# Moving the scaled triangles of the axis stages behind each third of a chunk

## The chip, the cores and the metric

The kernel runs on one core of a Trainium2 chip. The metric is the device time of one execution in microseconds (us), the median of several runs. Five instruction queues work side by side: PE (TensorE, matrix products into PSUM), DVE (VectorE, elementwise work and scans), ACT (ScalarE, functions of one input with a scale and a bias), POOL (GpSimd, elementwise work in SBUF, and here the issue of accumulating DMAs) and SP (SyncE, the other DMAs). They wait for each other through semaphores that are written out by hand.

## The reference

Four layers follow each other: a convolution with a Mamba block, a layer with two Mamba-like scans along the two axes of the image, a filter layer and a second Mamba block. The change lies in the second one. Its selective scan has 96 states for each of 192 channels, in sequences of 64 steps, and is not computed step by step but with cumulative sums:

```python
dA = jnp.einsum('bld,dn->bldn', delta, A)
dB_u = jnp.einsum('bld,bld,bln->bldn', delta, u, B)
c = ...                                  # suffix sums of dA along the sequence
c = jnp.exp(jnp.minimum(c, 15.0))
x = jnp.cumsum(dB_u * c, axis=1) / (c + 1e-06)
y = jnp.einsum('bldn,bln->bld', x, C)
return y + u * D
```

For each state n the kernel therefore needs c, the product of c with delta u and with B, a cumulative sum of it along the sequence, and the product of that sum with 1/(c + 1e-6) (the "ratio") and with C, added up over n.

## The kernel before, in words

`phase_axis` runs twice, for the vertical and for the horizontal scan; its tensors carry the prefix h_ in the first and w_ in the second. One body (index T, 64 bodies a stage) treats 128 positions of two image halves. The 96 states of each half stand in pairs, so a body has 96 pairs P = 0 to 95, each with two states, and 12 chunks of eight pairs. Bodies 1 to 60 are turns of a loop with six bodies each; the others are written out.

What happens to a pair P of chunk ch = P // 8:

- PE makes the exponents of a chunk in three groups j = 0, 1, 2 (`fill`, L1679 to L1690), each in two halves b. They go to the four banks of `pe_e`, two banks a group, so a group may only be filled when the ratio of the group two before it has been read (`s_r`).
- ACT reads each group twice: `c_group` (L1368 to L1375) makes a third of c into `cbuf`, `r_group` (L1392 to L1398) a third of the ratio into `rbuf`. `cbuf` and `rbuf` hold two chunks, so the first c of a chunk waits until the last sum of the chunk before last is done (`s_z`), the first ratio until VectorE has used that chunk (`s_wd`).
- `product` multiplies c with delta u. VectorE does it (L1189, L1195) for five of eight pairs, GpSimd (`OTHER`, L1531) for those with P % 8 in 3, 5, 7, some eight pairs ahead. Both wait for all three thirds of c (`s_c` at 3 ch + 3).
- PE's `sums` (L1692 to L1709) multiplies with a triangle of ones, which is the cumulative sum. Where the product left out the factor B (`SCALED`: pairs with P % 8 in 1, 3, 5, 7, with a few exceptions), the triangle itself is scaled by B. ACT makes these scaled triangles in `triangles` (L1377 to L1390), two instructions a pair, into a ring of six slots `tb`; a slot is free when the sum of the pair six before in `SCALED` is done.
- VectorE's `weighted` (L1247) multiplies a sum with C and the ratio. The results go to three kinds of buffers: `wr`, a ring that GpSimd adds to `sm` (L1509); `held`; and `sent`, two blocks that GpSimd adds to `held` with an accumulating DMA (L1515). A full buffer makes `weighted` wait for GpSimd's add or for the DMA's landing. GpSimd in its turn waits for a DMA before it does the next add that carries a DMA behind it.

The front of the next body runs in between. At chunk 3 ACT computes abs, relu, sigmoid and logarithm of the step sizes (`parts`, `log`, L1330 to L1340, with two loads of a function table). VectorE's scan `prefix` (L1166, both inputs in SBUF) stands behind pair 38. The order on each engine is written out by hand; there is no planner. ACT's order for a chunk nx, while VectorE and PE are one chunk behind, is the loop at L1425: c 0, ratio 0, c 1, ratio 1, triangles part 0, c 2, ratio 2, triangles part 1, and then whatever of the front belongs there. `CUTS` has two entries, so part 0 is the first scaled pair of the chunk and part 1 all others. A chunk has four scaled pairs, chunks 0 and 10 five and chunk 4 two.

Of the kernel before, what the change touches and what calls it, by code (L numbers as in the profile page):

```python
# [800 lines left out]
def phase_axis(nc, sem, ident_in, tag, w, x_s, pd_s, acc_s, vertical):  # L801

    with ExitStack() as ctx:
# [90 lines left out]
        def steps_of(first, last):  # L894

            if first:
                return dict(X=4, DT=5, BC=6, Z=7)
            return dict(Y=2, O=3) if last else dict(X=2, DT=3, BC=4, Y=5, O=6, Z=7)
# [57 lines left out]
        def bodies(eng):  # L956

            yield 0, 0, 0, 0, True, False
            with eng.Fori(0, TURNS) as m:
                for k in range(1, BODY + 1):  # L960
                    yield m * BODY + k, k % 2, k % 3, m * (BODY // 2) + (k + 1) // 2, False, False
            for T in range(TURNS * BODY + 1, NT2):
                yield T, T % 2, T % 3, (T + 1) // 2, False, T == NT2 - 1

        CUTS = (0, 1)

        raw = cbuf[:].rearrange("p a n d -> p (a n d)")
        raw2 = rbuf[:].rearrange("p a n d -> p (a n d)")
# [19 lines left out]
        with nc.Block() as block:  # L988
# [301 lines left out]
            def _(act):  # L1290
# [23 lines left out]
                def columns(F, gates):  # L1314

                    act.wait_ge(s_xt, (F >> 2) * 32 + 32)
                    if gates is not None:
                        act.wait_ge(s_ff, gates)
                    a.activation(xs[:], xt3[:, :, bass.ds((F & 7) * 2, 2)].rearrange("p h s -> p s h"),
                                 ACT.Copy).then_inc(s_xs, 1)  # L1320

                def sig_x(f):
                    act.wait_ge(s_ff, f + 1)
                    a.activation(th[:], pf[:, 0:JB * TB], ACT.Sigmoid).then_inc(s_th, 1)

                def sig_z(f):
                    act.wait_ge(s_ff, f + 1)
                    a.activation(th[:], pf[:, 0:JB * TB], ACT.Sigmoid).then_inc(s_tz, 1)

                def parts(f):  # L1330

                    act.wait_ge(s_ff, f + 1)
                    a.activation(ab[:], pf[:, 0:JB * TB], ACT.Abs).then_inc(s_act, 1)
                    a.activation(rl[:], pf[:, 0:JB * TB], ACT.Relu).then_inc(s_fe, 1)

                def log(F):
                    act.wait_ge(s_act, F * 2 + 1)
                    a.activation(ab[:], ab[:], ACT.Sigmoid).then_inc(s_act, 1)
                    act.wait_ge(s_act, F * 2 + 2)
                    a.activation(ab[:], ab[:], ACT.Ln).then_inc(s_ln, 1)  # L1340

                def bc_copy(f, q):
                    act.wait_ge(s_ff, f + 1)
                    a.activation(bct[:, q], pf[:, 0:4 * NX], ACT.Copy).then_inc(s_fe, 1)

                def piece1(F):
                    act.wait_ge(s_sfx, F + 1)
                    if not (isinstance(F, int) and F == 0):
                        act.wait_ge(s_pd, F * 96)
                    a.activation(pieces[:, 0], sfx[:], ACT.Copy).then_inc(s_p1, 1)  # L1350

                def piece2(F):
                    act.wait_ge(s_rest, F + 1)
                    a.activation(pieces[:, 1], rest[:], ACT.Copy).then_inc(s_p2, 1)
# [13 lines left out]
                def c_group(T, ch, j, free):  # L1368
                    G = 3 * ch + j
                    if free:  # L1370
                        act.wait_ge(s_z, T * PAIRS + 8 * ch - 8)
                    act.wait_ge(s_e, T * GRP + 2 * GRP + G + 1)
                    a.activation(cbuf[:, ch % 2, :, 64 * j:64 * j + 64].rearrange("p n (b d) -> p b n d", b=2),  # L1373
                                 pe_e[:, G % 2 * 2:G % 2 * 2 + 2, :].rearrange("p b (n d) -> p b n d", d=32),
                                 ACT.Sigmoid, bias=C_BIAS).then_inc(s_c, 1)  # L1375

                def triangles(T, q, ch, part, bc_done, start=False):  # L1377

                    mine = [P for P in SCALED if P // 8 == ch]
                    if part == 0 and bc_done is not None:  # L1380
                        act.wait_ge(s_fe, bc_done)
                    for P in mine[part:] if part == len(CUTS) - 1 else mine[part:part + 1]:
                        g, n, i = P // 48, (P % 48) * 2, SCALED.index(P)
                        if not start or i >= RING:
                            act.wait_ge(s_z, T * PAIRS + (SCALED[i - RING] + 1 if i >= RING else
                                                          SCALED[i - RING] + 1 - PAIRS))
                        for m in range(2):
                            ins = a.activation(tb[:, i % RING, m, :], tri[:], ACT.Copy,  # L1388
                                               scale=bct[:, q, g * 2 * NX + n + m:g * 2 * NX + n + m + 1])
                        ins.then_inc(s_tb, 1)  # L1390

                def r_group(T, ch, j, free):  # L1392
                    G = 3 * ch + j
                    if free:
                        act.wait_ge(s_wd, T * PAIRS + 8 * ch - 6)
                    a.activation(rbuf[:, ch % 2, :, 64 * j:64 * j + 64].rearrange("p n (b d) -> p b n d", b=2),  # L1396
                                 pe_e[:, G % 2 * 2:G % 2 * 2 + 2, :].rearrange("p b (n d) -> p b n d", d=32),
                                 ACT.Sigmoid, bias=R_BIAS, scale=-1.0).then_inc(s_r, 1)  # L1398
# [20 lines left out]
                c_group(0, 0, 2, False)  # L1419
                r_group(0, 0, 2, False)  # L1420
                triangles(0, 0, 0, 1, None, True)
                for T, par, third, half, first, last in bodies(act):
                    F, q, x3, x1, f_at = T + 1, 1 - par, (third + 1) % 3, (third + 2) % 3, steps_of(first, last)
                    base = T * 6
                    for ch in range(12):  # L1425
                        if ch == 11:
                            if last:
                                break
                            TT, nx, free, slot, ready = F, 0, True, q, base + f_at['BC'] + 1
                        else:  # L1430
                            TT, nx, free, slot, ready = T, ch + 1, not (first and ch == 0), par, None
                        fresh = first and ch == 0
                        if ch == XS_CH and vertical and not last:
                            columns(F, 4 if first else base + 2)
                        c_group(TT, nx, 0, free)
                        r_group(TT, nx, 0, free)
                        c_group(TT, nx, 1, False)
                        r_group(TT, nx, 1, False)
                        triangles(TT, slot, nx, 0, ready, fresh)
                        c_group(TT, nx, 2, False)  # L1440
                        r_group(TT, nx, 2, False)
                        triangles(TT, slot, nx, 1, None, fresh)
                        if not last:
                            if ch == SX_CH:
                                sig_x(base + f_at["X"])
                            if ch == DT_CH:
                                parts(base + f_at["DT"])
                            if ch == LOG_CH:
                                log(F)
                            if ch == BC_CH:  # L1450
                                bc_copy(base + f_at["BC"], q)
                            if ch == P1_CH:
                                piece1(F)
                            if ch == P2_CH:
                                piece2(F)
                            if ch == SZ_CH:
                                sig_z(base + f_at["Z"])
                        if ch == O_CH and not first:
                            out(T - 1, base + f_at["O"])
# [732 lines left out]
```

## Time and profile before

| | us |
|---|---|
| three timed runs, median | 17,346.53 |
| lowest and highest | 17,337.49 and 17,361.01 |
| profiled execution, span | 17,344.5 |
| VectorE busy in it | 15,921.2 |
| PE busy | 15,345.0 |
| ScalarE busy | 15,021.8 |
| GpSimd busy | 14,270.5 |

The page gives no time for the profiled execution beside its span, which is 2.0 us below the median of the runs. Busy times are of the whole program. An instruction's duration in a timeline includes the tail in which the next one on the same engine has already begun, so what an instruction costs its engine is read from one start to the next.

### The profile page before, as it was taken

Reading aid. Unit: us, or ns where it says so; the run is one execution under the profiler, and the core shown is the slowest. Engines: PE = TensorE matmul, PEld = TensorE weight load, DVE = VectorE, ACT = ScalarE, POOL = GpSimd, SP = SyncE. Lnnn points to the kernel's source line nnn. Section 1 sums busy time; section 2 is a strip of 40 time slices with the busy share of each in tenths; the row PEclk is TensorE's granted clock in tenths of the full one; section 3 lists DMA queues with packets and bytes.
Section 4 is the critical chain, followed back from the end, with each engine's and each line's share of the span. In section 5 each row is a group of like instructions: output and inputs, shape, how many; then the busy total and the mean of one; then the engine's idle time right before and its main releaser. Section 6 shows DMA issues by size and latency. Waiting matters only on the chain. (4 is left out here: it accounts for less than half of the span.)

```text
span 17344.5 us, 317054 instructions
## 1 busy us (share of the span) xinstructions
PE 15345.0 (88%) x72568; PEld 9862.9 (57%) x72568; DVE 15921.2 (92%) x42443; ACT 15021.8 (87%) x26177; POOL 14270.5 (82%) x11720
## 2 busy tenths in 40 slices
PE   8888999999999999999799999998998999997788
PEld 3335666666666666666566666666666666663233
DVE  7999999999999999999899999999999999996799
ACT  7768999999998999999799999999989999894588
POOL 4668888888888888888788888888888888886677
PEclk9999999999999999999899999999999999998899
DMA  2004444444444444444344444444444444443000
GB/s 42 16 18 73 83 83 82 84 83 81 82 83 82 83 83 84 83 80 82 67 84 83 83 84 83 82 81 83 83 81 86 82 81 82 83 82 58 20 15 14
DMA packets 1146585, 1251.52 MB, mean 72 GB/s; under 512 B 919521, under 2 KB 938621, under 8 KB 1144701
## 3 DMA queue, kind: packets, MB, share of 16 engines
q0 software_dynamic: 202752, 1006.72, 30.5%
q1 hardware_dynamic: 938596, 221.43, 10.4%
q8 instruction: 707, 11.58, 0.3%
q14 instruction: 1178, 9.64, 0.2%
q10 hardware_dynamic: 3352, 2.14, 0.1%
HBM read 152.05 MB, written 71.35 MB: 13 GB/s over the span
## 5 line engine op out<-in xcount | busy, mean ns | idle before, releaser
L1509 POOL TENSOR_TENSOR h_sm<-h_sm,h_wr 128x768 f32<-128x768 f32 x1536 | 3004.8, 1956 | 201.4 <-DMA h_held<-h_sent 96.9
L1509 POOL TENSOR_TENSOR w_sm<-w_sm,w_wr 128x768 f32<-128x768 f32 x1536 | 2992.2, 1948 | 152.9 <-DVE w_wr L1247 86.1
L1709 PE MATMUL w_pz<-w_xr,w_tri 128*128 128x384 f32 x6144 | 2725.1, 526 | 385.0 <-DVE w_sent L1247 166.5
L1709 PE MATMUL h_pz<-h_xr,h_tri 128*128 128x384 f32 x6144 | 2710.9, 523 | 369.2 <-DVE h_sent L1247 166.6
L1531 POOL TENSOR_TENSOR w_cbuf<-w_cbuf,w_dxs 128x384 f32<-128x384 f32 x2176 | 2369.0, 1124 | 763.2 <-ACT w_cbuf L1373 739.3
L1531 POOL TENSOR_TENSOR h_cbuf<-h_cbuf,h_dxs 128x384 f32<-128x384 f32 x2176 | 2367.0, 1126 | 725.4 <-ACT h_cbuf L1373 700.3
L1373 ACT ACTIVATE w_cbuf<-w_pe_e 128x1024 f32<-128x1024 f32 x2304 | 2366.2, 1027 | 604.5 <-PE w_pz L1705 366.7
L1373 ACT ACTIVATE h_cbuf<-h_pe_e 128x1024 f32<-128x1024 f32 x2304 | 2370.2, 1029 | 548.4 <-PE h_pz L1705 314.5
L1396 ACT ACTIVATE w_rbuf<-w_pe_e 128x1024 f32<-128x1024 f32 x2304 | 2372.6, 1030 | 65.4 <-DVE w_wr L1247 57.1
L1396 ACT ACTIVATE h_rbuf<-h_pe_e 128x1024 f32<-128x1024 f32 x2304 | 2373.3, 1030 | 53.1 <-DVE h_wr L1247 45.7
L1247 DVE SCALAR_TENSOR_TENSOR w_wr<-w_pz,w_bct,w_rbuf 128x192 f32<-128x192 f32 x6144 | 2208.1, 411 | 152.9 <-POOL w_sm L1509 93.3
L1247 DVE SCALAR_TENSOR_TENSOR h_wr<-h_pz,h_bct,h_rbuf 128x192 f32<-128x192 f32 x6144 | 2208.0, 411 | 135.5 <-POOL h_sm L1509 75.9
L1195 DVE SCALAR_TENSOR_TENSOR h_xr<-h_cbuf,h_bct,h_pdx 128x192 f32<-128x192 f32 x6144 | 2243.7, 407 | 18.6 <-PE h_pdx L1655 12.0
L1195 DVE SCALAR_TENSOR_TENSOR w_xr<-w_cbuf,w_bct,w_pdx 128x192 f32<-128x192 f32 x6144 | 2243.7, 407 | 18.3 <-PE w_pdx L1655 11.6
L1388 ACT ACTIVATE h_tb<-h_tri,h_bct 128x128 f32<-128x128 f32 x6144 | 1977.6, 408 | 0.0
L1388 ACT ACTIVATE w_tb<-w_tri,w_bct 128x128 f32<-128x128 f32 x6144 | 1976.6, 407 | 0.0
L1688 PE MATMUL w_pe_e<-w_decay,w_lt 128*128 128x256 bf16 x9216 | 1776.8, 275 | 143.9 <-ACT w_rbuf L1396 110.3
L1688 PE MATMUL h_pe_e<-h_decay,h_lt 128*128 128x256 bf16 x9216 | 1772.8, 274 | 143.8 <-ACT h_rbuf L1396 110.5
L1247 DVE SCALAR_TENSOR_TENSOR w_sent<-w_pz,w_bct,w_rbuf 128x192 f32<-128x192 f32 x4608 | 1642.4, 411 | 235.9 <-PE w_pz L1709 91.9
L1247 DVE SCALAR_TENSOR_TENSOR h_sent<-h_pz,h_bct,h_rbuf 128x192 f32<-128x192 f32 x4608 | 1642.4, 411 | 223.7 <-PE h_pz L1709 83.2
L686 POOL TENSOR_TENSOR m_gv<-m_hs,m_cv 128x512 f32<-128x512 f32 x1024 | 1321.9, 1302 | 624.1 <-DVE m_hs L512 576.1
L1705 PE MATMUL h_pz<-h_cbuf,h_tb 128*128 128x192 f32 x8704 | 1820.6, 332 | 11.5 <-DVE h_sent L1247 11.2
(383 smaller groups left out, 30646.8 us busy)
## 6 DMA issues: line engine op xcount, KB each, us to landing
h_held<-h_sent POOLq DMA_DIRECT2D x576, 768.0 KB, 5.8
w_held<-w_sent POOLq DMA_DIRECT2D x576, 768.0 KB, 5.9
h_lt<-pieces_s SPq DMA_DIRECT2D x512, 96.0 KB, 7.1
h_held<-h_held POOLq DMA_DIRECT2D x128, 384.0 KB, 4.0
w_lt<-pieces_s SPq DMA_DIRECT2D x512, 96.0 KB, 7.8
w_held<-w_held POOLq DMA_DIRECT2D x128, 384.0 KB, 4.0
pieces_s<-h_pieces SPq DMA_DIRECT2D x384, 48.0 KB, 2.1
pieces_s<-w_pieces SPq DMA_DIRECT2D x384, 48.0 KB, 2.1
```

The lines of the kernel that those rows point to most:

```text
L686: tt(gv[:, n % GV, :], hs[:, n, :], cv[:, n % CV, :], ALU.mult).then_inc(s_g, 1)
L1195: ins = v.scalar_tensor_tensor(xr[:, P % 3, m * DX:(m + 1) * DX], cbuf[:, ch % 2, (n + m) % 16, :], bct[:, par, g * 2 * NX + n + m:g * 2 * ...
L1247: ins = v.scalar_tensor_tensor(place(g, u, (P % 2) * 2 + m), pz[:, P % 2, m * DX:(m + 1) * DX], bct[:, par, g * 2 * NX + NX + n + m:g * 2 ...
L1373: a.activation(cbuf[:, ch % 2, :, 64 * j:64 * j + 64].rearrange("p n (b d) -> p b n d", b=2), pe_e[:, G % 2 * 2:G % 2 * 2 + 2, :].rearrang ...
L1388: ins = a.activation(tb[:, i % RING, m, :], tri[:], ACT.Copy, scale=bct[:, q, g * 2 * NX + n + m:g * 2 * NX + n + m + 1])
L1396: a.activation(rbuf[:, ch % 2, :, 64 * j:64 * j + 64].rearrange("p n (b d) -> p b n d", b=2), pe_e[:, G % 2 * 2:G % 2 * 2 + 2, :].rearrang ...
L1509: tt(sm[:, g], sm[:, g], wr[:, RINGED.index((g, u)) % 3], ALU.add).then_inc(s_add, 1)
L1531: tt(c2, c2, dxs[:, g:g + 1, :].broadcast_to([128, 2, DX]), ALU.mult).then_inc(s_xo, 1)
L1688: mm = t.matmul(dst, lt[:, par, g * JQ + m, :], decay[:, m, n0:n0 + 16, :], start=True, stop=True)
L1705: mm = t.matmul(pz[:, P % 2, m * DX:(m + 1) * DX], tb[:, i % RING, m, :], x[:, m * DX:(m + 1) * DX], start=True, stop=True)
L1709: t.matmul(pz[:, P % 2, 0:2 * DX], tri[:], x, start=True, stop=True).then_inc(s_z, 1)
```

## The change

In a chunk ScalarE makes the first scaled pair behind ratio 0, the second behind ratio 1 and the others behind ratio 2. Before, it was the first behind ratio 1 and all others behind ratio 2. The prologue for chunk 0 gets a third call. Nothing else is changed; the instructions and their waits are the same ones in another order.

```diff
-        CUTS = (0, 1)
+        CUTS = (0, 1, 2)
...
                 triangles(0, 0, 0, 1, None, True)
+                triangles(0, 0, 0, 2, None, True)
...
                         c_group(TT, nx, 0, free)
                         r_group(TT, nx, 0, free)
+                        triangles(TT, slot, nx, 0, ready, fresh)
                         c_group(TT, nx, 1, False)
                         r_group(TT, nx, 1, False)
-                        triangles(TT, slot, nx, 0, ready, fresh)
+                        triangles(TT, slot, nx, 1, None, fresh)
                         c_group(TT, nx, 2, False)
                         r_group(TT, nx, 2, False)
-                        triangles(TT, slot, nx, 1, None, fresh)
+                        triangles(TT, slot, nx, 2, None, fresh)
```

## Rows read from the trace of the kernel before

**Rows 1.** The page: span, and busy time of each engine.

```profile
span 17344.5 us, 317054 instructions
PE 15345.0 (88%) x72568; PEld 9862.9 (57%) x72568; DVE 15921.2 (92%) x42443; ACT 15021.8 (87%) x26177; POOL 14270.5 (82%) x11720
```

**Rows 2.** Windows, first axis stage: busy PE, PEld, DVE, ACT, POOL, granted clock, DMA.

```profile
2800.00:3800.00 1000.00, 911.66 (x4645) 630.48 (x4646) 932.80 (x2741) 913.00 (x1614) 865.54 (x714) 0.98 0.48 82
```

**Rows 3.** Waits of VectorE, 2,900 to 15,500 us: total us, times, longest.

```profile
DVE w_wr L1247 <- POOL w_sm L1509: 90.3, 121, 1.6
...
DVE w_sent L1247 <- DMA w_held<-w_sent: 59.2, 50, 2.7
...
DVE h_sent L1247 <- DMA h_held<-h_sent: 42.6, 22, 2.9
```

**Rows 4.** Timeline of ScalarE, body 34, chunks 4 and 5: start, duration, [idle before].

```profile
5176.79 0.71 ACT L1388 ACTIVATE h_tb<-h_tri,h_bct 128x128 f32<-128x128 f32 x2
5177.66 1.02 ACT L1373 ACTIVATE h_cbuf<-h_pe_e 128x1024 f32<-128x1024 f32 x1 [0.15 <-PE h_pe_e L1688]
...
5185.42 1.02 ACT L1396 ACTIVATE h_rbuf<-h_pe_e 128x1024 f32<-128x1024 f32 x1
...
5188.13 0.71 ACT L1388 ACTIVATE h_tb<-h_tri,h_bct 128x128 f32<-128x128 f32 x2
5188.72 1.04 ACT L1373 ACTIVATE h_cbuf<-h_pe_e 128x1024 f32<-128x1024 f32 x1
```

**Rows 5.** Timeline of PE, body 34, pairs 32 to 34.

```profile
5183.88 0.91 PE L1709 MATMUL h_pz<-h_xr,h_tri 128*128 128x384 f32 x2 [0.39 <-DVE h_sent L1247]
5186.49 0.39 PE L1688 MATMUL h_pe_e<-h_decay,h_lt 128*128 128x256 bf16 x2 [1.70 <-ACT h_rbuf L1396]
```

**Rows 6.** Timeline of VectorE: scan of body 30, then body 34 from pair 35.

```profile
4744.43 1.95 DVE L1166 TENSOR_TENSOR_SCAN h_sf<-h_mask,h_rl 128x384 f32<-128x384 f32 x1
...
5187.62 0.74 DVE L1247 SCALAR_TENSOR_TENSOR h_sent<-h_pz,h_bct,h_rbuf 128x192 f32<-128x192 f32 x2 [1.19 <-PE h_pz L1709]
...
5190.23 0.73 DVE L1195 SCALAR_TENSOR_TENSOR h_xr<-h_cbuf,h_bct,h_pdx 128x192 f32<-128x192 f32 x2
...
5191.53 1.08 DVE L1166 TENSOR_TENSOR_SCAN h_sf<-h_mask,h_rl 128x384 f32<-128x384 f32 x1
```

**Rows 7.** Timeline of GpSimd beside these scans, body 30 and body 34.

```profile
4743.75 1.81 POOL L1509 TENSOR_TENSOR h_sm<-h_sm,h_wr 128x768 f32<-128x768 f32 x1
...
5189.83 1.96 POOL L1531 TENSOR_TENSOR h_cbuf<-h_cbuf,h_dxs 128x384 f32<-128x384 f32 x2 [2.28 <-ACT h_cbuf L1373]
```

**Rows 8.** The scan's line, first stage: duration ns shortest/median/longest.

```profile
L1166 DVE TENSOR_TENSOR_SCAN h_sf<-h_mask,h_rl x64: 958/1091/1945, 1298.7 to 8321.2; 128x384 f32<-128x384 f32 x64
```

**Rows 9.** Windows, pairs 32 to 40 of three bodies; then pairs 86 to 95.

```profile
1601.27:1614.35 13.08, 10.05 (x41) 6.16 (x40) 10.83 (x29) 10.98 (x18) 10.35 (x10) 0.87 0.42 83
5183.09:5194.28 11.19, 8.73 (x41) 5.33 (x40) 10.00 (x29) 10.74 (x18) 8.83 (x8) 1.00 0.36 71
15500.04:15513.02 12.98, 9.98 (x41) 6.18 (x40) 10.77 (x30) 10.85 (x18) 10.43 (x10) 0.87 0.43 85
5245.00:5256.00 11.00, 8.68 (x45) 5.46 (x43) 8.85 (x27) 9.47 (x19) 10.08 (x7) 1.00 0.36 72
```

**Rows 10.** Timeline of PE, body 34, pair 93.

```profile
5252.05 0.91 PE L1709 MATMUL h_pz<-h_xr,h_tri 128*128 128x384 f32 x2 [1.72 <-DVE h_wr L1247]
```

**Rows 11.** Timeline of ScalarE, body 34, chunk 9.

```profile
5219.22 1.02 ACT L1373 ACTIVATE h_cbuf<-h_pe_e 128x1024 f32<-128x1024 f32 x1 [0.98 <-PE h_pz L1705]
...
5222.88 0.70 ACT L1388 ACTIVATE h_tb<-h_tri,h_bct 128x128 f32<-128x128 f32 x2
5223.50 1.02 ACT L1373 ACTIVATE h_cbuf<-h_pe_e 128x1024 f32<-128x1024 f32 x1
```

**Rows 12.** Timeline of GpSimd, body 34, pair 68.

```profile
5224.60 1.00 POOL L1531 TENSOR_TENSOR h_cbuf<-h_cbuf,h_dxs 128x384 f32<-128x384 f32 x1 [1.31 <-ACT h_cbuf L1373]
```

**Rows 13.** Timeline of VectorE, body 34, pair 92.

```profile
5251.26 1.39 DVE L1247 SCALAR_TENSOR_TENSOR h_wr<-h_pz,h_bct,h_rbuf 128x192 f32<-128x192 f32 x4 [1.47 <-POOL h_sm L1509]
```

## The prediction

> **What bounds the kernel now.** I began with the page. Its span is 17,344.5 us, 2.0 us under the median of the three timed runs (17,346.5); the sum below is made in the span and 2 us are added at the end. Over the whole program VectorE is busiest [rows 1]. The change touches only the two axis stages, 64 bodies each and some 112 us a body, so I read the windows of such a stage next: VectorE works 93% of it, ScalarE and PE 91%, GpSimd 87% [rows 2]. The reader is to see that no engine has room for long waits, and that VectorE's remaining 7% is what can still be lost or won. The waits of VectorE name what ends them [rows 3]: GpSimd's adds (L1509), the accumulating DMAs that GpSimd issues, and matmuls. In the timelines, which I read last, these waits stand at the same pairs in every body. Three places matter: pair 35 of 96, the scan behind pair 38, and pairs 80 to 94.
>
> **What the change does to ScalarE's order.** A chunk costs ScalarE the same instructions as before: three c, three ratio and, in most chunks, four pairs of triangles. A pair of triangles takes 0.59 us from its start to the next c (5188.13 to 5188.72) [rows 4]. Before, one pair stood ahead of the third c; now two do. So c and ratio 1 come 0.59 us later, c and ratio 2 also, and two pairs of triangles instead of three stand behind them. The first c of most chunks doesn't move: it waits for the last sum of the chunk before last (chunk 9, below, shows it). Triangles are not what anyone waits for: their matmuls appear in none of these waits, so having them earlier wins nothing directly. What can be won is a wait of ScalarE that the moved pair fills, what can be lost is a later third c.
>
> **Pair 35: 0.29 us earlier.** In body 34 of the first stage the third c of chunk 4 begins 0.87 us behind its pair of triangles instead of 0.59, since PE's fill isn't there yet (5176.79 to 5177.66) [rows 4]. The second pair now fills those 0.28 to 0.29 us. All that follows in this chunk on ScalarE (ratio, abs, relu, logarithm with two table loads) comes 0.29 us sooner, and so the first ratio of chunk 5. PE waits 1.70 us for exactly this ratio [rows 5], in 126 bodies (the last of each stage prepares no next one and has no such wait), and VectorE 1.19 us behind it [rows 6]. These shrink to about 1.41 and 0.90.
>
> **The scan behind pair 38: the gain turns into 0.29 us of loss.** From that first ratio to the third c of chunk 5 it is 3.30 us now (5185.42 to 5188.72) [rows 4] and will be 3.30 + 0.59 = 3.89. That c lands 1.04 us after its start, at 5189.76; in old clock time it will land at 5189.76 - 0.29 + 0.59 = 5190.06. GpSimd starts on it at once (its product begins 0.07 us behind it, after waiting 2.28 us) [rows 7], so its two products end 0.30 later, at about 5192.09. VectorE's product for pair 40 started at 5190.23, 0.47 us behind the landing [rows 6]. Coming 0.29 earlier it would now start at 5189.94, so it waits until about 5190.13. It is followed 1.30 us later by the scan: 5191.43 instead of 5191.53. There the second effect bites. The scan took 1.08 us when a GpSimd product had 0.26 us to go, and 1.95 when an add had 1.13 to go (4743.75 + 1.81 against 4744.43) [rows 6, 7]: both end 0.82 us behind the GpSimd operation in flight at their start. Over all bodies the median is 1.09 and the shortest 0.96 [rows 8]. Now 0.66 us of a product will be left, so it takes about 1.48 us and ends at 5192.91 instead of 5192.61. VectorE is full from there on, so I take **+0.30 us a body, 126 x 0.30 = +38 us**. Bounds: -0.29 if VectorE gets past both waits (-37 us) and +0.59 if nothing of the gain at pair 35 survives (+74).
>
> The Trainium skill (GPSIMD Engine Reference, section 1, Specifications) says that GpSimd's SBUF interfaces are shared with VectorE and contended by VectorE instructions with two SBUF inputs, which this scan has. Read as an even sharing, the scan would lose half of the common time: 0.96 + 0.33 = 1.29 us here, 0.2 less than I take, and the sum would be 25 us lower, at no change at all. The same reading gives 0.96 + 0.57 = 1.53 for the measured 1.95, so the rows decide for the full wait.
>
> **Pairs 68 to 94: later by up to 0.52 us.** In chunk 9 the first c has waited 0.98 us for PE, the third c starts 4.28 us behind it (5219.22, 5223.50) [rows 11], with no more than some 0.05 us spent on PE's fill, as 0.62 instead of 0.59 between triangles and c shows. With 0.59 added and that gone it starts about 0.52 later. GpSimd has been waiting 1.31 us for it [rows 12], and from there it runs without a break but for its own DMAs to the end of the body; VectorE waits for its adds at pair 92, 1.47 us in this body [rows 13], and again at pair 94. So here GpSimd sets the end, and a later start passes on. Where VectorE's wait at pair 80 is for the DMA of a block that GpSimd has issued behind this c, the landing also depends on SyncE's loads, which don't move; 72 waits are of that kind (22 + 50) [rows 3] in some 112 bodies, so about 81 of 126. For these I take half, 0.26, for the other 45 the whole 0.52: 81 x 0.26 + 45 x 0.52 = **+45 us**. Bounds: 45 x 0.52 = 23 and 126 x 0.52 = 66.
>
> **The granted clock: about 68 us back.** In 42 of the 126 bodies PE's granted clock falls to 1.2 GHz behind the 1.70 us wait at pair 34; pairs 32 to 40 then take 13.08 and 12.98 us (the first and the last of the 42) at a mean granted clock of 0.87, and 11.19 without it [rows 9]: 1.8 us each. Elsewhere in the axis stages PE sits idle for 1.35 to 1.85 us 60 times, 35 of them at pair 93, and never does the clock fall behind one; the 1.72 us of body 34 is one of them, at a granted clock of 1.00 [rows 9, 10]. What sets the wait at pair 34 apart is that PE was idle for 0.39 us shortly before it [rows 5]. At 1.41 us I expect 4 falls instead of 42: 38 x 1.8 = **-68 us**. Bounds: 0 and -76.
>
> **Pair 93 may pay something.** PE's waits there grow with GpSimd's lateness, from up to 1.85 towards 2.3 us. I give 14 of the 35 long ones a fall of the clock. It then lasts into pairs where PE has slack, so its price lies between 0 and the 1.8 of pair 34; I take 0.7: **+10 us**. Bounds 0 and +25.
>
> **Other chunks.** The third c comes up to 0.59 us later in chunks 0, 3, 4, 8, 10 and 11 too; VectorE needs it more than 1 us after it lands there, and GpSimd, which waits for it, waits again for the next. Fills wait for the first ratio (unmoved) or for ratios with over 0.9 us to spare. In chunks 1, 2 and 6 ScalarE waits for the fill longer than 0.59 us, so c 2 stays. The ring of six triangle slots gives no new wait: the slots that are asked for earlier belong to sums that the first c has waited for. SyncE and its queue don't move. Zero for all these; were one cover short by 0.1 us in each body, it would be 13 us.
>
> **Sum.** +38 + 45 - 68 + 10 = +25 us: 17,344.5 + 25 + 2 = **17,372 us**, 0.15% over the median. About 0.2% (35 us) is what a measurement of this kernel can tell from no change.
>
> **Rivals.**
> *Slower, the clock keeps falling.* If the shorter wait at pair 34 is followed by a fall as often as before, the 68 us don't come: 17,440. For it: the wait stays at 1.41 us, with idle stretches ahead of it. Against it: the 60 waits elsewhere. It decides from about 6 more falls than I expect (25 + 6 x 1.8 = 36 us). Chance 0.12.
> *Slower, GpSimd's lateness passes whole.* All bodies pay 0.52 (+66) and pair 93 its upper bound (+25): +38 + 66 - 68 + 25 = +61, 17,408. For it: GpSimd runs without a break behind pair 68. Against it: in two thirds of the bodies a DMA that is slowed by other traffic stands in between. Chance 0.22.
> *Faster, the 0.29 us at pair 35 stay.* If neither the later c nor GpSimd's product holds up the scan: -37 + 45 - 68 + 10 = -50, 17,297. For it: VectorE's product had 0.47 us to spare. Against it: 0.59 is more. Chance 0.13.
> *It doesn't matter.* ScalarE's order hides behind VectorE, which works 93% of the time, and the clock is as before: 17,346. Against it: the waits named end on ScalarE. Chance 0.08. An evenly shared scan (1.08 us lengthened by half of 0.40 us instead of all of it, and so 0.2 us a body less) would end there too, at 17,372 - 25 = 17,347; the 1.95 us stand against it, and it has 0.02 of the 0.08. That is the reading of the GPSIMD Engine Reference above.
>
> **How the numbers follow.** The forecast holds 0.45; its own range is 17,345 to 17,400. For the whole I take 17,305 to 17,430: it takes in the second and most of the third rival, leaves out the first and a tail below. Within 0.2%: 0.38 of the forecast's chance, 0.02 of the second, 0.03 of the third rival, 0.06 of the last, 0.49 together. Slower: 0.07 + 0.12 + 0.20 + 0.01 = 0.40. Faster: 0.10 of the third and 0.01 of the last, 0.11.
>
> **What would show it.** Right: PE's wait for the first ratio of chunk 5 at 1.4 us and hardly a body over 12.5 us between pairs 32 and 40; the scan's median up from 1.09 to about 1.5 us; a wait of VectorE's pair 40 for the third c; GpSimd's wait of 1.31 us at pair 68 grown to 1.8, and VectorE's waits at pairs 92 and 94 longer. Wrong: a scan still at 1.09 us (then the third rival), falls of the clock at pair 34 as frequent as before (the first), or waits at pairs 80 to 94 unchanged.

## The result: 62 us slower

| | median us | lowest and highest | executions |
|---|---|---|---|
| before | 17,348.9 | 17,333.0 and 17,362.2 | 6 |
| changed | 17,411.2 | 17,401.3 and 17,435.3 | 6 |

The ratio is 1.0036, with a 95% interval of 1.0024 to 1.0048: 62 us, or 0.36%, slower. The forecast was 17,372, within 0.2%; the time lies 39 us above it, past the forecast's own range (17,400) and inside the whole one (17,430).

The trace of the changed kernel is of the longest of its six executions, and 24 us over their median. That has to be kept in mind when it is set against the trace of before, which is 2 us below its median. The page begins with span and busy times [rows 1]:

```profile
span 17433.4 us, 317054 instructions
...
PE 15346.0 (88%) x72568; PEld 9871.1 (57%) x72568; DVE 15980.5 (92%) x42443; ACT 15017.8 (86%) x26177; POOL 14258.0 (82%) x11720
```

VectorE is busy 59 us longer with the same 42,443 instructions, so some of them must take longer. The scan does: its median in the first stage was 1,091 ns [rows 8]. The columns are shortest/median/longest ns, and first and last start:

```profile
L1166 DVE TENSOR_TENSOR_SCAN h_sf<-h_mask,h_rl x64: 957/1518/2260, 1295.8 to 8389.2; 128x384 f32<-128x384 f32 x64
```

**Chunks 4 and 5.** Body 33 of the first stage has no fall of the clock in the changed kernel and stands for body 34 of before [rows 4 to 7]. ScalarE first, chunks 4 and 5:

```profile
5092.84 0.70 ACT L1388 ACTIVATE h_tb<-h_tri,h_bct 128x128 f32<-128x128 f32 x2
5093.43 1.03 ACT L1373 ACTIVATE h_cbuf<-h_pe_e 128x1024 f32<-128x1024 f32 x1
...
5100.61 1.02 ACT L1396 ACTIVATE h_rbuf<-h_pe_e 128x1024 f32<-128x1024 f32 x1
...
5104.49 1.03 ACT L1373 ACTIVATE h_cbuf<-h_pe_e 128x1024 f32<-128x1024 f32 x1
```

The third c of chunk 4 follows its triangles without a wait now (0.59 us, it was 0.87), and from the first ratio to the third c of chunk 5 it is 3.88 us (it was 3.30). PE, VectorE and GpSimd in the same body, in this order:

```profile
5101.69 0.39 PE L1690 MATMUL h_pe_e<-h_decay,h_lt 128*128 128x256 bf16 x2 [1.43 <-ACT h_rbuf L1396]
...
5109.54 0.92 PE L1707 MATMUL h_pz<-h_xr,h_tb 128*128 128x192 f32 x4 [0.80 <-DVE h_wr L1247]
```

```profile
5102.81 0.74 DVE L1247 SCALAR_TENSOR_TENSOR h_sent<-h_pz,h_bct,h_rbuf 128x192 f32<-128x192 f32 x2 [0.92 <-PE h_pz L1711]
5103.47 0.73 DVE L1195 SCALAR_TENSOR_TENSOR h_xr<-h_cbuf,h_bct,h_pdx 128x192 f32<-128x192 f32 x2
5104.12 1.38 DVE L1247 SCALAR_TENSOR_TENSOR h_wr<-h_pz,h_bct,h_rbuf 128x192 f32<-128x192 f32 x4
5105.56 0.74 DVE L1195 SCALAR_TENSOR_TENSOR h_xr<-h_cbuf,h_bct,h_pdx 128x192 f32<-128x192 f32 x2
5106.22 0.73 DVE L1247 SCALAR_TENSOR_TENSOR h_wr<-h_pz,h_bct,h_rbuf 128x192 f32<-128x192 f32 x2
5106.87 1.52 DVE L1166 TENSOR_TENSOR_SCAN h_sf<-h_mask,h_rl 128x384 f32<-128x384 f32 x1
5108.31 0.52 DVE L1189 TENSOR_TENSOR h_xr<-h_cbuf,h_pdx 128x384 f32<-128x384 f32 x1
```

```profile
5105.61 1.97 POOL L1533 TENSOR_TENSOR h_cbuf<-h_cbuf,h_dxs 128x384 f32<-128x384 f32 x2 [2.59 <-ACT h_cbuf L1373]
```

In the kernel before, this instruction stood ahead of the product for pair 40 (5190.23 [rows 6]):

```profile
5188.92 1.39 DVE L1247 SCALAR_TENSOR_TENSOR h_wr<-h_pz,h_bct,h_rbuf 128x192 f32<-128x192 f32 x4
```

Read in this order, the rows show the whole exchange. PE's wait shrinks from 1.70 to 1.43 us and VectorE's from 1.19 to 0.92. The third c of chunk 5 lands at 5104.49 + 1.03 = 5105.52. The product for pair 40 starts right behind it, 1.44 us after the instruction ahead of it, where it was 1.31: it has waited 0.13 us, and since the wait is so short it stands nowhere in brackets. The scan starts with 5107.58 - 5106.87 = 0.71 us of GpSimd's product to go and ends 0.81 us behind that product, 0.44 us longer than before. This holds for every body: in each of the 13 traces of this study 126 of the 128 scans start while GpSimd is at work, and all of them end 0.81 or 0.82 us behind the operation in flight. The first scan of each stage meets none and takes 0.96 us. PE's wait at pair 39 (0.80 us in this body, 0.21 before) only follows from the scan.

**The end of the body.** ScalarE's chunk 9 and GpSimd's pair 68 [rows 11, 12]:

```profile
5134.99 1.02 ACT L1373 ACTIVATE h_cbuf<-h_pe_e 128x1024 f32<-128x1024 f32 x1 [1.04 <-PE h_pz L1707]
...
5139.81 1.02 ACT L1373 ACTIVATE h_cbuf<-h_pe_e 128x1024 f32<-128x1024 f32 x1
```

```profile
5140.91 1.00 POOL L1533 TENSOR_TENSOR h_cbuf<-h_cbuf,h_dxs 128x384 f32<-128x384 f32 x1 [1.61 <-ACT h_cbuf L1373]
```

From the first to the third c it is 4.82 us, 0.54 more than the 4.28 of before. GpSimd, having come there a little later itself, waits 1.61 instead of 1.31 us; the prediction's 1.8 comes only in the run with chunk 9 alone, below (1.84 in the median body). Behind it the waits of VectorE, between 2,900 and 15,500 us (total us, times, longest), answer to [rows 3]:

```profile
DVE w_wr L1247 <- POOL w_sm L1511: 113.8, 131, 1.6
DVE h_wr L1247 <- POOL h_sm L1511: 67.5, 95, 1.6
...
DVE h_sent L1247 <- DMA h_held<-h_sent: 64.9, 32, 3.7
...
DVE w_sent L1247 <- DMA w_held<-w_sent: 58.0, 44, 3.1
```

The kernel before has, beside those rows,

```profile
DVE h_wr L1247 <- POOL h_sm L1509: 61.7, 92, 1.6
```

The adds of the second stage cost 23.5 us more than before (113.8 against 90.3), the DMAs of the first 22.3 more (64.9 against 42.6, 32 instead of 22 waits); the adds of the first cost 5.8 more and the DMAs of the second 1.2 less. By pair, VectorE's mean wait in a body grew from 0.99 to 1.18 us at pair 80 and from 0.84 to 0.98 at pair 92; at pair 94, where the prediction expected more too, it stayed at 0.49.

**The clock.** In a body of either kind, pairs 32 to 40 read so [rows 9] (us, busy PE, PEld, DVE, ACT, POOL, granted clock, DMA):

```profile
5098.55:5110.06 11.51, 8.73 (x41) 5.33 (x40) 10.53 (x29) 10.49 (x17) 8.84 (x8) 1.00 0.35 70
5209.35:5222.62 13.27, 9.91 (x41) 6.39 (x40) 11.28 (x30) 10.60 (x17) 10.36 (x10) 0.87 0.41 82
```

The first is 0.32 us longer than before (11.19). The second still costs 1.76 us more than the first, with the clock at 1.2 GHz for a part of it. There are 38 such bodies of the 126 that prepare a next one, where 42 were before. The clock falls at another place too: between pairs 79 and 82, where PE's longest waits are 3.2 us before and 4.0 here, 13 times before and 18 times here. What these falls cost is not separated; it is part of what pairs 79 to 94 cost.

### The profile page after: what moved, and what is told of

Its sections match the earlier page's. It is cut to its first block and busy times, and to the rows that moved or that the text cites. A ratio compares the mean times of both kernels' runs of the same rounds, so it can differ in the third digit from the quotient of the medians.

```text
span 17433.4 us, 317054 instructions
## 1 busy us (share of the span) xinstructions
PE 15346.0 (88%) x72568; PEld 9871.1 (57%) x72568; DVE 15980.5 (92%) x42443; ACT 15017.8 (86%) x26177; POOL 14258.0 (82%) x11720
## 3 DMA queue, kind: packets, MB, share of 16 engines
q10 hardware_dynamic: 3352, 2.14, 0.1%
## 5 line engine op out<-in xcount | busy, mean ns | idle before, releaser
L1388 ACT ACTIVATE w_tb<-w_tri,w_bct 128x128 f32<-128x128 f32 x6144 | 2041.9, 407 | 0.0
L1388 ACT ACTIVATE h_tb<-h_tri,h_bct 128x128 f32<-128x128 f32 x6144 | 2041.5, 407 | 0.0
```

## The experiments

A body is counted as one with a fall when its pairs 32 to 40 last over 0.9 us longer than in the median body, by VectorE's starts. A fall is counted in the trace of one execution, a median is of several. All runs with their differences to the executions of before on the same chip:

| kernel | median us | ratio and 95% interval | difference us | PE's wait at pair 34 | falls at pair 34 |
|---|---|---|---|---|---|
| before | - | - | - | 1.70 | 42 |
| changed | 17,411.2 | 1.0036 [1.0024, 1.0048] | +62 | 1.43 | 38 |
| changed, second trace | 17,408.9 | 1.0033 [1.0020, 1.0046] | +59 | 1.43 | 27 |
| new order in chunk 4 alone | 17,274.6 | 0.9959 [0.9945, 0.9972] | -77 | 1.43 | 20 |
| in chunk 5 alone | 17,419.8 | 1.0042 [1.0028, 1.0056] | +68 | 1.70 | 50 |
| in chunk 9 alone | 17,408.2 | 1.0033 [1.0020, 1.0045] | +57 | 1.70 | 49 |
| in chunks 4 and 5 | 17,360.2 | 1.0006 [0.9997, 1.0015] | +11 | 1.43 | 35 |
| in all but 5 | 17,358.0 | 1.0004 [0.9996, 1.0013] | +8 | 1.43 | 28 |
| in all but 4, 5, 9 | 17,350.7 | 1.0002 [0.9994, 1.0011] | +1 | 1.70 | 41 |
| pair 39's triangles late (late39) | 17,191.7 | 0.9912 [0.9898, 0.9925] | -160 | 1.12 | 0 |
| late39 again | 17,202.0 | 0.9910 [0.9895, 0.9925] | -155 | 1.12 | 0 |
| late39, new order in chunk 9 | 17,250.9 | 0.9936 [0.9922, 0.9949] | -107 | 1.12 | 0 |
| late39, third c of chunk 9 early | 17,164.7 | 0.9888 [0.9873, 0.9903] | -193 | 1.12 | 0 |

All edits but one touch only the order. `triangles` takes a list of pairs instead of a part, and `order` says which pairs stand behind ratio 0, 1 and 2 of a chunk:

```diff
-        CUTS = (0, 1)
+        NEW = (4,)
...
+        def order(ch):
+
+            m = scaled(ch)
+            return (m[:1], m[1:2], m[2:]) if ch in NEW else ([], m[:1], m[1:])
```

**The new order in chunk 4 alone** (`NEW = (4,)`).

> The new order in chunk 4 alone, the old one in all other chunks. Theory A (places): the wait of ScalarE for PE's fill is used up, the first ratio of chunk 5 comes 0.29 us sooner, the third c of chunk 5 too, so the scan stays at 1.09 us and VectorE keeps the gain: 126 x 0.29 = 37 us less than before, about 17,312. The granted clock by A: PE's wait at pair 34 is 1.41 us as in the changed kernel, where 38 falls came behind it, so 30 to 42 falls and no gain from them. Rival B (the clock reacts to the long wait at pair 39 that the changed kernel has and this one has not): falls all but vanish, 37 + 38 x 1.8 = 105 us less, about 17,244. Rival C (GpSimd sets the end of the body and takes the gain back): no difference, 17,349.

Measured: 77 us less, twice the 37 of the places alone and short of the 105 with the falls gone. The trace has 10.92 us for pairs 32 to 40 without a fall and 12.69 with one, and 20 falls:

```profile
5053.72:5064.64 10.92, 8.73 (x41) 5.33 (x40) 10.00 (x29) 10.48 (x17) 8.82 (x8) 1.00 0.36 72
11957.82:11970.51 12.69, 9.91 (x41) 6.41 (x40) 10.70 (x30) 10.59 (x17) 10.35 (x10) 0.87 0.44 87
```

The pace is 0.27 us better than before (11.19), 34 us in 126 bodies, and 22 falls fewer at 1.77 us are 39 more: 73 together. So A holds for the pace, and both A's "no gain from the falls" and B's "all but vanish" are wrong. Rival C falls: GpSimd does not take the gain back.

**Chunk 5 alone** (`NEW = (5,)`).

> The new order in chunk 5 alone. Theory A (the scan waits for the GpSimd operation in flight): the third c of chunk 5 lands 0.59 us later, VectorE's product for pair 40 waits 0.2 us for it, the scan starts while GpSimd's product has 0.66 us to go and takes 1.48 instead of 1.09 us; together 0.59 us a body, 74 us more, about 17,423. Rival B (the scan shares evenly with GpSimd): 0.2 + 0.2 = 0.4 us a body, 50 us more, 17,399, scan at 1.29 us. Rival C (VectorE's 0.47 us of spare time are enough and the loss is made up behind it): no difference, 17,349.

Measured: 68 us more. The scan's line and a body without a fall:

```profile
L1175 DVE TENSOR_TENSOR_SCAN h_sf<-h_mask,h_rl x64: 958/1516/2372, 1298.3 to 8375.6; 128x384 f32<-128x384 f32 x64
```

```profile
5101.63:5113.39 11.76, 8.73 (x41) 5.33 (x40) 10.52 (x29) 10.73 (x18) 8.82 (x8) 1.00 0.35 68
```

The scan takes 1.52 us and not the 1.29 of an even sharing, and pairs 32 to 40 are 0.57 us longer: A, with 0.57 for 0.59. (0.57 us in 126 bodies are 72 us; the trace also has 8 falls more than that of before, 14 us, and is 82 us longer.)

**Chunk 9 alone** (`NEW = (9,)`).

> The new order in chunk 9 alone. Theory A (GpSimd's lateness passes whole, by its adds and by the DMAs that it issues): 126 x 0.52 = 66 us more, about 17,415; the DMA whose landing VectorE waits for at pair 80 is issued 0.52 us later and lands as much later. Rival B (the forecast: the DMA-bound bodies take half): 45 us more, 17,394. Rival C (GpSimd makes it up before the body ends): under 15 us, 17,349 to 17,364.

Measured: 57 us more, between A and B. With 49 falls in the trace against 42 before, part of it can be the clock's, so this run doesn't tell the two apart; the pair of late39 runs below does. C falls.

**Chunks 4 and 5, all but 5, all but 4, 5 and 9, and the changed kernel again.** `NEW` is (4, 5), all but 5, and all but 4, 5 and 9.

> The new order in chunks 4 and 5 alone, which leaves the changed kernel's 1.0 us wait of PE at pair 39 behind the 1.43 us at pair 34. The pace between falls is 0.31 us a body slower than before, 39 us. Theory A (the falls follow the wait at pair 34 alone): some 20 falls in place of 42, 40 us back, together no difference, about 17,350. Rival B (the wait at pair 39 brings them): 38 falls as in the changed kernel's trace, 7 us back, 17,383.

> The changed kernel with the old order in chunk 5 alone. Theory A (each place by itself): what chunk 4 alone gave (77 us less than before) and what chunk 9 alone cost (57 us more) add up, the other chunks are worth nothing: 20 us less than before, about 17,330. Falls of the clock at pair 34 some 20, as with chunk 4 alone, since PE's wait there is 1.43 us in both. Rival B (what the other chunks cost was hidden in the sum): 13 us more than that or worse, 17,343 and up.

> The new order in all chunks but 4, 5 and 9. Theory A (later thirds of c are covered by more than 1 us everywhere): no difference, 17,351, within 10 us. Rival B (a cover is short by 0.1 us in each body): 13 us more or worse.

> The changed kernel once more, unedited, for a second trace of it. Its first trace was of the slowest of its six executions. Theory A (that execution had more falls of the clock than the others, by chance): some 20 to 30 falls at pair 34 and a span near 17,410. Rival B (the falls are as frequent as before in every execution): about 38 again.

The other chunks are worth nothing (+1 us). The interval, -10 to +19 us, would not tell the 13 us of a cover that is short by 0.1 us; but from pair 41 to pair 79 neither this trace nor those of the changed kernel differ from the trace of before by more than 2 us, and from pair 95 to the next pair 32 they are longer by 6 us at most.

Chunks 4 and 5 together cost 11 us: 0.31 a body is 39, and the 35 falls of the trace give back 12 of it. The other 16 are not of pairs 32 to 40: there the trace is 24 us longer than that of before, and 10 us shorter between pair 95 and the next pair 32, a stretch in which the two traces of late39 differ by 7 us. The median lies between the two expectations, and falls were neither 20 nor 38. They don't sort by the long wait at pair 39 (38, 27 and 35 with it, 20 and 28 without). The changed kernel's second trace has 27 falls where its first had 38, so the number varies from execution to execution of one kernel.

"All but 5" should have come out at -20 and came out at +8. Its trace adds up: it is 14 us shorter than that of before, 62 us in pairs 32 to 40 (35 of the pace, 25 of 14 falls fewer) against 50 us more in pairs 79 to 94. But it is of the second shortest of 12 executions, 25 us under their median. Their mean granted clock is 0.978, as low as that of before, while the runs with chunk 4 alone and with chunks 4 and 5 have 0.980. Whether the longer executions have more falls at pair 34, no trace here shows.

**Pair 39's triangles late (late39).** The other direction, at the same places:

```diff
...
+            if ch == 4:
+                return [], m[:1], []
+            if ch == 5:
+                return [], scaled(4)[1:], m
+            return [], m[:1], m[1:]
```

> The other direction: the triangles of pair 39 leave the place behind chunk 4's second ratio and third c and stand between ratio 1 and the third c of chunk 5, where those of pair 41 stood; these go behind ratio 2 of chunk 5. So the first ratio of chunk 5 and its third c both come 0.59 us sooner. Theory A (places): PE's wait at pair 34 is 1.11 us, the scan stays at 1.09 us, VectorE keeps 0.59 us a body, 74 us less than before, about 17,275, if the clock falls as often; if 1.11 us is short enough that it falls no more, 42 x 1.8 = 76 us less on top, about 17,199. Rival B (a later first c of chunk 6, for which ScalarE has one more pair of triangles ahead, takes the gain): no difference, 17,349, with waits of PE or VectorE at pairs 40 to 56 that were not there.

Measured: 160 us less, A with the clock (17,199 expected, 17,192 measured). The waits of PE for ScalarE's ratio, between 2,900 and 15,500 us, first in the kernel before and then in late39:

```profile
PE w_pe_e L1688 <- ACT w_rbuf L1396: 107.0, 63, 2.1
...
PE h_pe_e L1688 <- ACT h_rbuf L1396: 83.1, 49, 1.7
```

```profile
PE w_pe_e L1700 <- ACT w_rbuf L1406: 73.6, 65, 2.1
...
PE h_pe_e L1700 <- ACT h_rbuf L1406: 54.6, 49, 1.1
```

In the first stage that is 1.11 us each (54.6/49) against 1.70 (83.1/49). Not one of the 126 bodies has a fall there, in any of the four traces of kernels with this order. The two idle stretches of PE just ahead of the wait, 0.17 and 0.39 us, are the same in bodies of before, of the changed kernel, of chunk 4 alone and of late39; what differs there is the length of the wait. Body 33, pairs 32 to 40, and its scan, which starts with 0.26 us of GpSimd's product to go (that ends at 5049.14 + 1.96), as before:

```profile
5042.98:5053.59 10.61, 8.73 (x41) 5.33 (x40) 10.00 (x30) 10.60 (x19) 8.83 (x8) 1.00 0.38 76
```

```profile
5050.84 1.08 DVE L1177 TENSOR_TENSOR_SCAN h_sf<-h_mask,h_rl 128x384 f32<-128x384 f32 x1
```

The pace is 0.58 us better, 73 us, and the missing 42 falls are 75: 148 of the 160. Rival B falls.

**Chunk 9 without the clock's noise.** late39 has no falls at pair 34, so it is the better base to price chunk 9. (Between pairs 79 and 82 the three traces below have 23, 21 and 19.) Three kernels on one chip:

> late39 once more, unedited, as the base of the next two on the same chip: no fall of the clock at pair 34, about 17,192.

> late39 with the new order in chunk 9, so that the cost of chunk 9 is measured without falls of the clock at pair 34 in either kernel. Theory A (GpSimd's lateness passes whole): 126 x 0.52 = 66 us more than late39, 17,258. Rival B (the forecast: bodies with the DMA wait take half): 45 us more, 17,237. Rival C (what the run with chunk 9 alone cost came from falls of the clock): under 25 us more.

> late39 with the opposite edit in chunk 9: all its triangles stand behind the last ratio, and PE makes the two halves of the last fill of chunk 9 one pair earlier (64 and 65 instead of 65 and 66), since the third c of chunk 9 waits for this fill as soon as no triangle stands ahead of it. The third c of chunk 9 comes 0.6 us sooner and GpSimd's wait for it shrinks from 1.3 to 0.7 us. Theory A (GpSimd sets the end of the body, in both directions): up to 0.5 us a body less, 126 x 0.5 = 63 us less than late39, 17,129. Rival B (only a delay passes on; sooner than before something else is late, the landings of accumulating DMAs above all): half or less, over 17,160. Rival C (no gain, 17,192): VectorE is the bound there and its waits at pairs 80 and 92 move elsewhere.

The new order in chunk 9 is `return m[:1], m[1:2], m[2:]` for it. The early third c is `return [], [], m`, and in PE's loop

```diff
+                        two = (0, 1) if ch == 8 else THIRD
-                        if at in THIRD and ch + 1 < 12:
-                            fill(T, par, ch + 1, 2, THIRD.index(at))
+                        if at in two and ch + 1 < 12:
+                            fill(T, par, ch + 1, 2, two.index(at))
...
```

Measured: 49 us more with the new order (17,250.9 against 17,202.0), 37 less with the early third c (17,164.7): B in both. The waits tell where the rest is. VectorE's for GpSimd's adds and for the accumulating DMAs, and GpSimd's own for these DMAs, in late39 again,

```profile
DVE w_wr L1258 <- POOL w_sm L1521: 88.3, 114, 1.6
...
DVE h_wr L1258 <- POOL h_sm L1521: 60.2, 90, 1.6
DVE w_sent L1258 <- DMA w_held<-w_sent: 56.5, 47, 2.9
...
DVE h_sent L1258 <- DMA h_held<-h_sent: 45.9, 24, 3.0
```

```profile
POOL h_sm L1521 <- DMA h_held<-h_sent: 85.0, 79, 2.9
...
POOL w_sm L1521 <- DMA w_held<-w_sent: 44.7, 87, 1.8
```

with the new order in chunk 9,

```profile
DVE w_wr L1260 <- POOL w_sm L1523: 105.5, 125, 1.6
DVE w_sent L1260 <- DMA w_held<-w_sent: 66.3, 50, 3.2
...
DVE h_wr L1260 <- POOL h_sm L1523: 64.8, 88, 1.6
DVE h_sent L1260 <- DMA h_held<-h_sent: 63.8, 28, 3.3
```

```profile
POOL h_sm L1523 <- DMA h_held<-h_sent: 78.5, 77, 2.6
...
POOL w_sm L1523 <- DMA w_held<-w_sent: 33.1, 61, 1.8
```

and with the early third c:

```profile
DVE w_wr L1260 <- POOL w_sm L1523: 78.7, 111, 1.6
...
DVE w_sent L1260 <- DMA w_held<-w_sent: 64.5, 46, 3.3
...
DVE h_wr L1260 <- POOL h_sm L1523: 51.4, 81, 1.6
...
DVE h_sent L1260 <- DMA h_held<-h_sent: 33.1, 20, 3.0
```

```profile
POOL h_sm L1523 <- DMA h_held<-h_sent: 93.8, 95, 3.5
POOL w_sm L1523 <- DMA w_held<-w_sent: 79.5, 110, 3.0
```

In these 112 bodies or so the four waits of VectorE add up to 250.9, 300.4 and 227.7 us: 49.5 more and 23.2 less. GpSimd's two add up to 129.7, 111.6 and 173.3: 18.1 less and 43.6 more. (The first trace of late39 has 249.9 and 126.7, so the sums of one kernel agree within 3 us.) Together the two changes are 67.6 and 66.8 us, about what GpSimd's wait for the third c tells (1.31 us in the median body, 1.84 and 0.70 with the two changes): 0.53 us later and 0.61 sooner, 59 and 68 us in 112 bodies. So GpSimd's waits for landings are the buffer. When it comes later it waits 18 us less for them, and when it comes sooner it gives 44 us of the gain back there. That a delay is taken up at VectorE's waits for landings, as the forecast had it, doesn't show: of the 49.5 us 27.7 are in those waits and 21.8 in those for adds. The last kernel is 193 us (1.1%) faster than before and the fastest of this study.

## Why the prediction came out as it did

The sum was +38 + 45 - 68 + 10 = +25. Term by term, with what the runs showed:

- **Pair 35, 0.29 us: right.** 0.27 in the trace (1.70 to 1.43 at PE, 1.19 to 0.92 at VectorE).
- **The scan, +0.30 us a body, +38: right.** 0.32 in body 33, 0.31 in the median body, 39 us. The parts were forecast as 0.19 us of wait and a scan of 1.48 us, and are 0.13 us and 1.52. The third rival (the gain stays) falls with it: the run with chunk 4 alone shows that the gain exists, and the one with chunk 5 alone what takes it.
- **Chunk 9, +45: right in size, the reason only in part.** 49 us measured without falls at pair 34, 57 with them; bounds 23 and 66. GpSimd's lateness was forecast as 0.52 us (0.54 in the trace). What halves it was looked for in VectorE's waits for landings at pair 80. The runs show it in GpSimd's own, which shrink by 18 us, about what is missing between 66 and 49. That the size came out so well is in part luck.
- **The clock, -68: wrong, and this is the step that failed.** I expected 4 falls instead of 42. The five traces with 1.43 us at pair 34 have 38, 27, 20, 35 and 28, on average 30; the four with 1.70 us have 42, 50, 49 and 41, 46 on average. 16 fewer at 1.77 us are 28 us, not 68. The prediction took 1.41 us for short enough because of 60 waits at other pairs behind which the clock never fell, and named the 0.39 us of idle time ahead of pair 34 as what makes this place special; but then waits elsewhere, without such idle time ahead, say nothing about which length is short enough here. late39 shows that 1.12 us is (0 falls in 4 traces). Between 1.12 and 1.43 nothing was tried. That the 0.39 us are what makes the place special was not tested either.
- **Pair 93, +10: didn't come.** PE's waits there did grow (of those over 0.7 us the median from 1.08 to 1.51), the longest didn't (2.05 and 1.84). Between pair 93 and the end of the body the clock falls 4 times in the 126 bodies of the trace before and 6 and 5 times in the two of the changed kernel, each time in the last body of a turn of the loop.
- **Other chunks, 0: right** (+1 us). One sentence ahead of it misreads the waits: VectorE does wait for matmuls with scaled triangles (`PE w_pz L1705` 60.2 us, 131 times), but PE waited only once a stage, some 3 us, for a triangle, so having them earlier indeed wins nothing.

With the measured terms the sum is 39 + 49 - 28 + 0 + 1 = +61 us; the two series have +62 and +59. The 28 are an average over kernels; the changed kernel's own second trace, which is of an execution 2 us over its median, has 15 falls fewer than the trace of before, 27 us. The traces divide in the same way. The first is 89 us longer than that of before, 29 us in pairs 32 to 40 (39 less 4 falls) and 62 us in pairs 79 to 94; the second 65 us, 8 and 53 us. The clock's term alone missed by 40 us. The measured time still lies inside the whole range because that reached 58 us above the forecast for the sake of another rival, the second, which isn't what happened: that is luck.

The first rival (the clock keeps falling) named the right mechanism and was to decide from 6 more falls than forecast; 23 and 34 more came. Its 17,440 was too far out, since the falls did become fewer. The second rival's 17,408 is nearest to the measured time, but it isn't what happened: chunk 9 didn't pass whole, and it kept the 68 us that didn't come. "It doesn't matter" falls too: chunks 4, 5 and 9 alone move the time by -77, +68 and +57 us.

The evenly shared scan, the prediction's own reading of what it cites from the Trainium skill, with 0.02 of the chances, is refuted by rows: the scan ends 0.81 us behind the GpSimd operation in flight and takes 1.52 us, where a loss of half of the 0.71 us in common would have made it 0.96 + 0.36 = 1.32. The Trainium skill (GPSIMD Engine Reference, section 1, Specifications) says that GpSimd's SBUF interfaces are shared with VectorE and contended by VectorE instructions with two SBUF inputs; the traces agree that such a scan is held up, and the 1.52 us decide that it is held up for the whole common time and not for half of it.

## What to carry to other kernels

An order that spreads filler evenly is right only where the filler stands in a wait: the same move won 0.27 us in chunk 4, cost 0.57 in chunk 5 and 0.39 (49/126) in chunk 9, so look chunk by chunk for what ends each wait, and put filler only there. When an instruction is moved, look at which operation of another engine it will meet at its new time: a scan that starts 0.45 us deeper into GpSimd's product cost 0.44 us, more than the 0.27 that had been saved ahead of it. And an expected gain from a clock that falls less often needs a trace in which the wait is shorter at that very place, since waits at other places don't carry over.

## What the runs showed of the hardware

- Behind a wait of PE of 1.43 us with 0.39 us of idle time shortly ahead of it the granted clock fell to 1.2 GHz in 20 to 38 of 126 bodies, behind 1.70 us in 41 to 50, behind 1.12 us in none. In two executions of the same kernel it was 38 and 27, and their spans differ by 24 us.
- The scan of 384 elements, both inputs in SBUF, took 0.96 us with no GpSimd operation in flight at its start, 1.08 with 0.26 us of GpSimd's product to go and 1.52 with 0.71 to go. 126 times the difference of the medians, 1.09 and 1.52 us, are 54 of the 59 us by which VectorE is busy longer with the same instructions: busy time is not always work.
- GpSimd is held up in its turn: in the trace of before the 84 adds (L1509) that start while the scan is in work take 2.46 to 2.49 us and end 1.61 to 1.63 us behind the scan; the other 2,988 take 1.83 us in the median and 2.14 at most. Here it starts 0.23 us behind the scan of body 34 before (5191.53 [rows 6]):

```profile
5191.76 2.47 POOL L1509 TENSOR_TENSOR h_sm<-h_sm,h_wr 128x768 f32<-128x768 f32 x1
```
